# GpSimd's weight splits in pieces of 512 columns

## The diff under test

Each matrix is 2048 columns wide (`WCOLS`), and `BLK` is 512. The high part is made by four multiplications of 512 columns, each followed by a wait for its end, and then the low part by four subtractions of 512 columns, each followed by such a wait, the last one as before. A set of weights takes 24 instructions where it took 6. The elements, the loads and what `w_split` tells are the same.

```diff
             def split(index, slot, m):
                 raw, high = w_raw[slot][:, m, :], w_parts[:, slot, 0, m, :]
                 pool.wait_ge(w_loaded[m], 16 * (index + 1))
-                step(nc.gpsimd.tensor_tensor(high, raw, one_col[:, :].to_broadcast([P, WCOLS]), ALU.mult))
-                done = nc.gpsimd.tensor_tensor(w_parts[:, slot, 1, m, :], raw, high, ALU.subtract)
+                low = w_parts[:, slot, 1, m, :]
+                for at in range(0, WCOLS, BLK):
+                    cols = slice(at, at + BLK)
+                    step(nc.gpsimd.tensor_tensor(high[:, cols], raw[:, cols], one_col[:, :].to_broadcast([P, BLK]), ALU.mult))
+                for at in range(0, WCOLS, BLK):
+                    cols = slice(at, at + BLK)
+                    done = nc.gpsimd.tensor_tensor(low[:, cols], raw[:, cols], high[:, cols], ALU.subtract)
+                    if at + BLK < WCOLS:
+                        step(done)
                 if m < 2:
                     step(done)
```

## The program it belongs to

```python
def geglu(x, w1, w2, w3):
    return jax.nn.gelu(x @ w1, approximate=False) * (x @ w2) @ w3

# x: 4096 x 256; w1, w2: 256 x 1024; w3: 1024 x 256
shared = geglu(xf, w1s, w2s, w3s)
idx = jnp.argmax(xf @ Wg, axis=-1)
final = jnp.zeros_like(xf)
for e in range(8):
    y = geglu(xf, W1[e], W2[e], W3[e])
    final = final + jnp.where((idx == e)[:, None], y, 0.0)
return shared + final
```

## Where the time went without the edit

| | |
|---|---|
| time, median of 3 | 1896.69 us (1892.49 to 1897.83) |
| time of the profiled execution | 1898.24 us |
| its span | 1895.7 us |
| TensorE matmul busy | 1745.8 us (92%) |
| ScalarE busy | 1161.8 us (61%) |
| VectorE busy | 661.7 us (35%) |
| GpSimd busy | 403.4 us (21%) |
| chain that ended last | TensorE 81%, GpSimd 5%, SyncE's queue 4% |
| GpSimd, low parts (line 715) | 27 instructions, 123.9 us |
| GpSimd, high parts (line 714) | 27 instructions, 97.5 us |
| granted TensorE clock, mean | 0.964 of full speed |

### Profiler output for the unedited kernel

One profiled execution on the slowest core, in us unless ns is written; L12 is line 12 of the kernel. 1 busy time (PEld: TensorE's weight loads), 2 busy tenths in 40 slices (PEclk: granted clock), 3 DMA queues, 4 the chain that ended last, 5 costly groups with the idle time before them and its releaser, 6 DMA issues.

```text
span 1895.7 us, 33337 instructions
## 1 busy us (share of the span) xinstructions
PE 1745.8 (92%) x10895; PEld 970.2 (51%) x10896; DVE 661.7 (35%) x1504; ACT 1161.8 (61%) x1434; POOL 403.4 (21%) x245
## 2 busy tenths in 40 slices
PE   7977999999999999999999989999997999999950
PEld 6822222222222222222222478888886887888840
DVE  6832222222222222222222344444452333333335
ACT  2367999999999999999999522222221222222210
POOL 5325000000000000000000023200024887365026
PEclk9988999999999999999999889999998999999985
DMA  7998432433424334243342020000002434031015
GB/s 188 327 209 242 60 63 36 66 47 51 65 34 66 54 45 66 34 64 59 40 66 45 12 89 12 12 12 12 1 34 70 150 103 150 24 115 67 28 50 144
DMA packets 137778, 142.62 MB, mean 75 GB/s; under 512 B 77792, under 2 KB 112224, under 8 KB 133728
## 3 DMA queue, kind: packets, MB, share of 16 engines
q1 hardware_dynamic: 124160, 102.21, 27.1%
q0 software_dynamic: 11248, 39.16, 6.4%
q10 hardware_dynamic: 2320, 0.57, 0.2%
HBM read 99.50 MB, written 42.40 MB: 75 GB/s over the span
## 4 chain that ended last, share of the span: by engine, by line
PE 81%; POOL 5%; SPq 4%; DMA 3%; issue 2%; DVE 2%; ACT 2%; POOLq 0%; ACTq 0%; DVEq 0%
PE psum L1431 25%; PE psum L1415 21%; PE psum L1506 17%; PE psum L1517 9%; PE psum L1526 3%; POOL y_rows L794 2%; SPq L595 2%; ACT probs L867 2%; POOL sorted_x_d L768 2%; PE psum L1465 2%; PE psum L1340 2%; DMA x_stage<-sorted_x_d 1%; PE psum L1460 1%; PE psum L1470 1%; POOL w_parts L715 1%
## 5 line engine op out<-in xcount | busy, mean ns | idle before, releaser
L867 ACT ACTIVATE probs<-psum 128x1024 f32<-128x1024 f32 x1024 | 942.7, 1134 | 50.4 <-DVE psum L1088 42.8
L1431 PE MATMUL psum<-probs,v_stack 128*32 128x512 f32 x4096 | 550.3, 610 | 0.0
L1415 PE MATMUL psum<-q_stack,k_stack 64*128 64x512 f32 x2048 | 460.2, 496 | 28.4 <-DMA v_stack<-v_d 11.6
L1415 PEld LDWEIGHTS psum<-q_stack,k_stack 64*128 64x128 f32 x2048 | 189.6, 185 | 565.0 <-ACT probs L867 540.2
L1088 DVE TENSOR_TENSOR psum<-psum,band 128x256 f32<-128x256 f32 (+3 forms) x608 | 217.2, 359 | 701.0 <-PE psum L1415 695.1
L1506 PE MATMUL psum<-w_parts,xt_hi 128*128 (+1 forms) x1088 | 349.3, 402 | 8.4 <-issue 3.9
L893 ACT ACTIVATE hidden<-psum 128x512 f32<-128x512 f32 x136 | 81.2, 597 | 335.9 <-PE psum L1506 335.9
L1506 PEld LDWEIGHTS psum<-w_parts,xt_hi 128*128 128x128 f32 x1088 | 201.5, 189 | 59.4 <-issue 16.4
L1506 PE MATMUL psum<-w_parts,xt_lo 128*128 (+1 forms) x544 | 215.2, 396 | 0.0
L1517 PE MATMUL psum<-w_parts,ht_hi 128*128 (+1 forms) x1088 | 204.4, 289 | 4.4 <-issue 2.6
L1174 DVE TENSOR_TENSOR hidden<-hidden,psum 128x512 f32<-128x512 f32 x136 | 93.5, 688 | 289.0 <-ACT hidden L893 289.0
(11 more groups left out here) (180 smaller groups left out, 983.0 us busy)
## 6 DMA issues: line engine op xcount, KB each, us to landing
w_raw<-in_L_ffn_W POOLq DMA_DIRECT2D x24, 1024.0 KB, 7.5
k_stack<-k_d SPq DMA_DIRECT2D x64, 256.0 KB
q_stack<-q_d SPq DMA_DIRECT2D x64, 128.0 KB
k_stack<-k_d SPq DMA_DIRECT2D x64, 128.0 KB
k_stack<-far_d SPq DMA_DIRECT2D x64, 112.0 KB
sorted_x_d<-zeros SPq DMA_DIRECT2D x1, 5120.0 KB, 38.9
x_stage<-sorted_x_d SPq DMA_DIRECT2D x37, 128.0 KB, 2.1
sorted_y_d<-y_sb SPq DMA_DIRECT2D x36, 128.0 KB, 1.7
```

The lines of the kernel that those rows point to most:

```text
L867: nc.scalar.activation(probs[:, at:at + 2, :], score_buf[BUF[n]], ACT.Exp).then_inc(exp_done, 1)
L1415: last = mm(buf[:, slot, :], k_stack[par][group, kc * P:(kc + 1) * P], q_stack[par][group, at:at + BLK], start=True, stop=True)
L1431: last = mm(p_acc[b][VCOLS * qb:VCOLS * (qb + 1), :], v_stack[b][:, kc, :], probs[:, c % RING * QB + 2 * half + slot, :], start=kc == 0, s ...
```

## Measured

Run time went up by 0.55%.

| | before | after |
|---|---|---|
| time, median | 1895.26 us (6 runs, 1891.72 to 1898.37) | 1905.85 us (6 runs, 1901.9 to 1909.67) |
| ratio of the times | | 1.0055, 95% interval 1.0035 to 1.0076 |
| time of the profiled execution | 1898.24 us | 1909.67 us |
| its span | 1895.7 us | 1907.9 us |
| GpSimd busy | 403.4 us, 245 instructions | 434.4 us, 407 instructions |

The kernel became slower by 10.6 us, by the medians.

What follows compares the result with a forecast made beforehand. The prediction took TensorE to bound the kernel, with GpSimd's splits beside it except expert 1's. Its sum was 1896.7 + 4.6 + 1.3, about 1902.6 us, with a range of 1898.8 to 1907.5.

Steps and rivals of the forecast that it cites:

- The path: Expert 1's split: TensorE's only wait for a low part in the routed stretch, 1.1 us, growing to about 5.7 us.
- The cost of a piece: GpSimd's 18 added instructions in expert 1's set: 0.22 to 0.29 us apiece with the wait, 4.0 to 5.2, taken as 4.6 us.
- The way to no visible loss: Expert 1's split: 0.15 us apiece with the wait, clock doesn't fall: plus 2.7 us, 1899.4 us; within 0.3% had chance 0.45.
- The clock: TensorE's multiplications after its longer idle time ahead of expert 1: a lower clock costs 0 to 2 us, taken as 1.3.
- The other sets: Sets after expert 1: every split moves with TensorE or keeps its reserve, so nothing was added.

## Afterwards

### Why the prediction was right in its path and short in its size

The main cause: cutting expert 1's split into pieces makes that one set 4.7 us longer on TensorE's path, TensorE's idle time ahead of expert 1 grows from 1.1 to 5.4 us, and the first tile behind it takes 8.2 us instead of 5.8 at a lower granted clock; on top of that the later splits shift the weights' loads of the next experts, so that rows for TensorE land later. In the two traces these are 4.4, 2.4 and 4.1 us. With pieces for expert 1's set alone the kernel was 6.8 us slower (ratio 1.0036, 1.0024 to 1.0049), with pieces for the other eight sets alone 3.6 us (1.0019, 1.0010 to 1.0029), with all of them 10.6 us by the medians (1.0055, 1.0035 to 1.0076).

- The size. The forecast was 1902.6 us, 5.9 us above the 1896.7 that it started from; the change cost 10.6 us. The measured 1905.85 us lies 1.7 us inside the upper end of the range, and 1.4 us of that are luck: the six executions of the kernel before have a median of 1895.26, below the time that the forecast started from.
- The path. The prediction said that only expert 1's split stands on the path, since it starts when the last shared tile is done and ends 1.1 us after TensorE could use it. That was right: the wait rose to 5.4 us, and no other set had one.
- The cost of a piece. It was set at 0.22 to 0.29 us, from instructions of 4, 1024 and 2048 columns and the gap of one wait, 4.0 to 5.2 us for the set. Measured: 0.26 us, 4.7 us. With a wait only behind each four pieces it was 0.14 us, so the wait is worth 0.12 us, more than the gap of 0.07 to 0.08 us that is seen between instructions. The way to no visible loss that the prediction named, 0.15 us for a piece with its wait and a clock that stays, failed on both. The Trainium skill, in GPSIMD Engine Reference, section Instruction dispatch, says that a core of GpSimd begins its share of the next instruction as soon as it is done with its own share, while a wait on the completion holds until all eight are done. The trace agrees: without the waits four low pieces took 5.0 us together, though each record is 1284 ns long, 5.1 us in sum.
- The clock. The prediction allowed 0 to 2 us for a lower clock behind the longer idle time and took 1.3. It was 2.4 us in the profiled execution: 24 multiplications took 8.21 us instead of 5.84, at a mean granted clock of 0.68, while 1.1 us of idle time before the change had left the clock at 1.00. The mechanism was right, the term too small. No run took the clock away alone; this size is read from the trace, and it varies: with pieces for expert 1's set alone the tile took 8.19 us, in the changed kernel with rows loaded early 7.46, and with a wait only behind each four pieces, where TensorE idled for 3.4 us, 8.52.
- The other sets. The prediction added nothing for them: their splits keep enough slack. This is the step that failed. TensorE indeed waited for none of them, but the loads of a later set start when the split before it has ended and TensorE has freed the slot, whichever is later, and the 128 KB load of the rows of the next tile (x_stage) lands later beside them. The median of the loads of such rows lands after 2.1 us; behind the weights' loads it took 5.4 to 6.8 us in the late tiles where it stands in the chain of the two kernels. TensorE has some 5 us to hide it: a landing that left TensorE idle for 0.24 us made two tiles 1.7 us longer, with gaps of 0.63 and 0.50 us behind it. Before the change four tiles were late, 8.5 us in all, after it five, 12.6 us: 4.1 us of the change. In the fifth the multiplications show only the two gaps, but the loading of weights ahead of them waited 0.17 us for the rows.
- Where those 4.1 us lie. 2.6 us are at the loads for experts 3, 4 and 5, whose distance to the load of x_stage the longer splits changed. With pieces for all sets but expert 1's, the tiles beside the loads for experts 3 and 4 were 4.7 and 5.0 us late. The other 1.5 us are at the loads for experts 6 and 7: GpSimd waits for TensorE ahead of them in both kernels, and they start 1.0 us ahead of the load of x_stage in both, so the longer splits moved nothing there. Nearly all of it, 1.4 us, is one down projection (the 24 multiplications with the third matrix) of 4.53 us instead of 3.12, at a granted clock of 0.67 instead of 1.00. The Trainium skill, in DMA: Bandwidth & Descriptors, section Queues, rings and completion order, says that each DMA engine takes turns between the queues that have work for it, a packet at a time, so the small load of one queue shares the engines with the large ones of another. The later landings agree with it; the turns themselves no run here shows.
- That it is the landing of these rows, and not something else of the weights' loads, was shown by issuing them some 4.3 us sooner, 6.2 us instead of 10.5 us behind the start of a tile. No tile was late any more, though single loads still took up to 6.5 us to land: the kernel before fell by 9.5 us, to 1886.84 us, the changed kernel to 1893.02 us, and the change cost 6.2 us between them instead of 10.6. In the traces of these two the longer wait is 3.9 us and the slower first tile 1.6, 5.5 us of the 6.2.

The terms of the prediction were 4.6 + 1.3 + 0 = 5.9 us. By the traces they are 4.4 + 2.4 + 4.1 = 10.9 us, and 10.6 us was measured. The term that was put at nothing is thus 4.1 us in these traces. What stays open is how much of it the change brings in every execution: the load of x_stage beside the last expert's weights, issued 1.0 us behind them in each of five kernels, took from 5.5 to 6.6 us to land, and its tile was 1.9 to 4.0 us late.

### What to carry to other kernels

Work beside the critical engine has two prices: the wait that it ends, which a row of the waits shows, and the moment at which it starts the next transfer, which no wait for it shows; so ask of each off-path delay which loads move and whose small loads they then meet. A small load that the critical engine needs every turn should be issued as soon as its buffer is free, ahead of a store that waits for later work: that alone was worth 9.5 us here, almost as much as the change cost. And where an engine's last result is 1 us late, every fixed cost added to it is paid in full, and more, when the clock of the waiting engine falls.

### What the runs showed of the hardware

- A wait for its own end behind each GpSimd instruction of 512 columns cost 0.12 us, beyond the gap of 0.07 us between the records: back-to-back instructions overlap by some 0.03 to 0.04 us.
- Late rows cost more than their lateness. Where the load of x_stage landed after 7.5 us, TensorE's down projection behind it took 4.64 us instead of 2.86. The stretches of that tile in the kernel with pieces for all but expert 1's set (the granted clock is the third number from the end):

```profile
1537.00:1544.00 7.00, 5.13 (x23) 3.81 (x21) 2.06 (x4) 1.20 (x2) 4.45 (x5) 1.00 1.03 394
1544.00:1551.00 7.00, 5.85 (x35) 5.62 (x36) 0.85 (x2) 0.68 (x2) 6.61 (x6) 0.76 0.06 19
```

The clock fell to 0.76 over the second stretch although TensorE was busy for 5.1 of the 7 us before it. The idle time does not tell alone whether that happens: in the changed kernel idle times of 1.68 and 0.67 us left the clock at 1.00 and the down projection at 3.12 us, while 1.45 and 0.64 us in a later tile were followed by a granted clock of 0.67 and 4.53 us. What decides it stays open.
